# A fused Mamba-2 and mixture-of-experts layer on eight cores: constants made on VectorE and GpSimd, two small moves on ScalarE, and the input's second half on ScalarE's DMA queue

### Which function is being tuned?

```python
x = x + _layernorm(_L0_attn_ref(_layernorm(x), ...))   # a Mamba-2 block
x = x + _layernorm(_L0_ffn_ref(_layernorm(x), ...))    # 16 experts, top 4, and a shared expert
# _L0_attn_ref
zxbcdt = u @ W_in                                      # 256 x 1156
z, xBC, dt = jnp.split(zxbcdt, [D_INNER, D_INNER + CONV_DIM], axis=-1)
dt = jax.nn.softplus(dt + dt_bias)
xBC = jax.nn.silu(causal_dwconv(xBC, conv_w, conv_b))
x, B, C = jnp.split(xBC, [D_INNER, D_INNER + NGROUPS * D_STATE], axis=-1)
A = -jnp.exp(A_log)
y, _final = ssd(x * dt[..., None], A * dt, B, C, CHUNK)    # decays: exp of segment sums under a causal mask
yg = (y + x_flat * D_full) * jax.nn.silu(z)
y = yg * jax.lax.rsqrt(jnp.mean(yg * yg, axis=-1, keepdims=True) + EPS) * norm_w
return y @ W_out
```

### Which lines change?

- The constant `seg_hi[:, 0, :]` of ones is written by VectorE as its first instruction, no longer by GpSimd, and the warming matmuls use it as both operands and wait for it alone. One more warming matmul is put behind the inverse root of the first half.
- Identity, `causal` and `later` are made by GpSimd from the ones with `affine_select`; their three loads are gone.
- The second half of x is loaded on ScalarE's queue as its first instruction, not second on SyncE's queue. The load of `small` goes behind the scaling of tile 1, and what depends on it (`aneg`) behind the high part of W_in's part 2.
- The high part of W_in's part 0 is made by GpSimd, not ScalarE.
- On TensorE the second half of x is turned ahead of the product with the low weights. On GpSimd the masks of tile 0 come ahead of the scaling of W_out.

```diff
--- before.py
+++ after.py
@@ -27,7 +27,7 @@
 
 W_IN_PARTS = [slice(2 * D_INNER, W_IN_COLS), slice(D_INNER, 3 * D_INNER // 2), slice(3 * D_INNER // 2, 2 * D_INNER), slice(0, D_INNER)]
 X_PARTS, Z_PART = (1, 2), 3
-WARM_UP, MORE, FILL = 8, 2, 3
+WARM_UP, MORE, AT_ROOT, FILL = 8, 2, 1, 3
 
 
 ROUTED_CHUNKS = EXPERTS * I_MOE // P
@@ -167,7 +167,6 @@
 
         ident = alloc("ident", [P, P])
         causal = alloc("causal", [P, P])
-        later = alloc("later", [P, P])
         later_r = alloc("later_r", [P, P], F32R)
         ones = alloc("ones", [P, 1])
         rows_r = [alloc(f"rows_r{i}", [P, P], F32R) for i in range(2)]
@@ -316,17 +315,15 @@
                 return sem("w_lo_done_dve"), 1
             return sem("w_lo_done"), c + (c < DVE_LOW)
 
+        x_v = x.rearrange("(q p) d -> p q d", p=P)
         with nc.Block() as block:
             @block.sync
             def _(sp):
                 w_in_v = w_in.rearrange("(k p) n -> p k n", p=P)
-                x_v = x.rearrange("(q p) d -> p q d", p=P)
-
-                for i in range(2):
-                    sp.dma_start(x_in[:, steps_of(i), :], x_v[:, steps_of(i), :]).then_inc(sem(f"x_loaded{i}"), 16)
+
+                sp.dma_start(x_in[:, steps_of(0), :], x_v[:, steps_of(0), :]).then_inc(sem("x_loaded0"), 16)
                 for i, cols in enumerate(W_IN_PARTS):
                     sp.dma_start(win_raw[:, :, cols], w_in_v[:, :, cols]).then_inc(sem(f"win_loaded{i}"), 16)
-                sp.dma_start(causal[:], causal_d).then_inc(sem("causal_loaded"), 16)
                 sp.dma_start(w_o[:], w_out.rearrange("(h p) n -> p h n", p=P)).then_inc(sem("wo_loaded"), 16)
                 sp.dma_start(rw_raw[:], gates_w.rearrange("(k p) e -> p k e", p=P)).then_inc(sem("rw_loaded"), 16)
                 sp.dma_start(index[:], index_d).then_inc(sem("index_loaded"), 16)
@@ -369,7 +366,6 @@
 
             @block.gpsimd
             def _(pool):
-                nc.gpsimd.memset(f32(seg_hi[:, 0, :]), 1.0)
                 for i in range(2):
                     nc.gpsimd.memset(f32(rows_r[i][:]), 0.0)
                 nc.gpsimd.memset(power[:], -0.5)
@@ -381,6 +377,11 @@
                     last = nc.gpsimd.memset(f32(rows_r[i][:, i * STATE:(i + 1) * STATE]), 1.0)
                 last.then_inc(sem("constants_set"), 1)
                 pool.wait_ge(sem("constants_set"), 1)
+                pool.wait_ge(sem("first_set"), 1)
+                all_ones = f32(seg_hi[:, 0, 0:P])
+                nc.gpsimd.affine_select(ident[:], all_ones, [[-1, P]], ALU.is_equal, 0.0, base=0, channel_multiplier=1).then_inc(sem("ident_set"), 1)
+                nc.gpsimd.affine_select(causal[:], all_ones, [[1, P]], ALU.is_ge, 0.0, base=0, channel_multiplier=-1).then_inc(sem("causal_set"), 1)
+                nc.gpsimd.affine_select(later_r[:], all_ones, [[-1, P]], ALU.is_ge, 0.0, base=-1, channel_multiplier=1).then_inc(sem("later_r_done"), 1)
                 nc.gpsimd.memset(c_act[:], 0.0)
                 nc.gpsimd.memset(f32(comb_hi[:]), 0.0)
                 nc.gpsimd.memset(f32(comb_lo[:]), 0.0)
@@ -388,12 +389,21 @@
                 pool.wait_ge(sem("pads_set"), 1)
                 nc.gpsimd.memset(f32(first_expert[0:1, :]), 1.0)
 
+                def high_win_first():
+                    cols = W_IN_PARTS[0]
+                    pool.wait_ge(sem("win_loaded0"), 16)
+                    nc.gpsimd.tensor_copy(win_hi[:, :, cols], win_raw[:, :, cols]).then_inc(sem("win_hi_first"), 1)
+
                 def split_win(i):
                     cols = W_IN_PARTS[i]
-                    pool.wait_ge(sem("win_hi_done"), i + 1)
+                    if i == 0:
+                        pool.wait_ge(sem("win_hi_first"), 1)
+                    else:
+                        pool.wait_ge(sem("win_hi_done"), i)
                     nc.gpsimd.tensor_tensor(win_lo[:, :, cols], win_raw[:, :, cols], f32(win_hi[:, :, cols]), ALU.subtract).then_inc(sem("win_lo_done"), 1)
 
 
+                high_win_first()
                 for i in range(len(W_IN_PARTS)):
                     split_win(i)
                     if i == 0:
@@ -401,8 +411,6 @@
                         nc.gpsimd.tensor_copy(wdt_both[:, :, 0:HEADS], win_hi[:, :, DT_COL:])
                         nc.gpsimd.tensor_copy(wdt_both[:, :, HEADS:], win_lo[:, :, DT_COL:]).then_inc(sem("wdt_done"), 1)
 
-                pool.wait_ge(sem("later_loaded"), 16)
-                nc.gpsimd.tensor_copy(later_r[:], later[:]).then_inc(sem("later_r_done"), 1)
                 pool.wait_ge(sem("rw_loaded"), 16)
                 nc.gpsimd.tensor_copy(rw_hi, rw_raw[:]).then_inc(sem("rw_hi_done"), 1)
 
@@ -410,9 +418,9 @@
 
                     if q == 0:
                         pool.wait_ge(sem("a_lo_done"), 1)
-                        pool.wait_ge(sem("causal_loaded"), 16)
-
-                        pool.wait_ge(sem("warm"), 3)
+                        pool.wait_ge(sem("causal_set"), 1)
+
+                        pool.wait_ge(sem("warm"), 4)
                     for dst, part in ((seg_hi, a_hi), (seg_lo, a_lo)):
                         last = nc.gpsimd.tensor_tensor(by_head(dst[:, q, :]), causal[:].unsqueeze(1).to_broadcast([P, HEADS, P]), over(f32(part[:, heads_of(q)]), P), ALU.mult)
                     last.then_inc(sem("seg_built"), 1)
@@ -464,8 +472,9 @@
                     nc.gpsimd.tensor_tensor(rs2[:], ve2[:], power[:, 0:PAIR], ALU.pow).then_inc(sem("rs2_done"), 1)
                     pool.wait_ge(sem("xn2_even_done"), 2)
 
+                masks(0)
                 scale_w_o()
-                for q in range(QS):
+                for q in range(1, QS):
                     masks(q)
                 pool.wait_ge(sem("rw_hi_done"), 1)
                 nc.gpsimd.tensor_tensor(rw_lo, rw_raw[:], f32(rw_hi), ALU.subtract).then_inc(sem("rw_lo_done"), 1)
@@ -496,13 +505,8 @@
 
             @block.scalar
             def _(act):
-                act.dma_start(small[:], small_d).then_inc(sem("small_loaded"), 16)
-                act.dma_start(ident[:], ident_d).then_inc(sem("ident_loaded"), 16)
+                act.dma_start(x_in[:, steps_of(1), :], x_v[:, steps_of(1), :]).then_inc(sem("x_loaded1"), 16)
                 nc.scalar.preload_act_table_set("natural_log_exp_and_others")
-                act.wait_ge(sem("small_loaded"), 16)
-                nc.scalar.activation(aneg[:], alog_row, ACT.Exp).then_inc(sem("a_exp_done"), 1)
-                act.wait_ge(sem("a_exp_done"), 1)
-                nc.scalar.activation(aneg[:], aneg[:], ACT.Copy, scale=-1.0).then_inc(sem("dt_step"), 1)
 
                 def high_win(i):
                     cols = W_IN_PARTS[i]
@@ -529,14 +533,17 @@
 
                 in_scale(0)
                 scale_x_odd(0)
-                high_win(0)
+                act.dma_start(small[:], small_d).then_inc(sem("small_loaded"), 16)
                 high_x(0)
                 in_scale(1)
                 scale_x_odd(1)
                 high_win(1)
                 high_x(1)
-                act.dma_start(later[:], later_d).then_inc(sem("later_loaded"), 16)
                 high_win(2)
+                act.wait_ge(sem("small_loaded"), 16)
+                nc.scalar.activation(aneg[:], alog_row, ACT.Exp).then_inc(sem("a_exp_done"), 1)
+                act.wait_ge(sem("a_exp_done"), 1)
+                nc.scalar.activation(aneg[:], aneg[:], ACT.Copy, scale=-1.0).then_inc(sem("dt_step"), 1)
 
                 def conv_start(o, m):
 
@@ -758,6 +765,7 @@
 
             @block.vector
             def _(dve):
+                nc.vector.memset(f32(seg_hi[:, 0, :]), 1.0).then_inc(sem("first_set"), 1)
 
                 def in_stats(i):
                     dve.wait_ge(sem(f"x_loaded{i}"), 16)
@@ -829,7 +837,7 @@
                 for o, back in ((2, 1), (3, 1), (2, 2), (3, 2), (4, 1), (2, 3), (4, 2), (3, 3), (4, 3)):
                     older_tap(o, o - 1, back)
 
-                dve.wait_ge(sem("causal_loaded"), 16)
+                dve.wait_ge(sem("causal_set"), 1)
                 dve.wait_ge(sem("cb_filled"), 1)
                 nc.vector.tensor_tensor(cb[:], p_cb[:].rearrange("p (q l) -> p q l", q=QS), causal[:].unsqueeze(1).to_broadcast([P, QS, P]), ALU.mult).then_inc(sem("cb_done"), 1)
 
@@ -1174,14 +1182,16 @@
 
                 def keep_warm(n):
                     for i in range(n):
-                        last = nc.tensor.matmul(bank[7][:], rows_r[0][:], seg_hi[:, 0, :], start=True, stop=True)
+                        last = nc.tensor.matmul(bank[7][:], seg_hi[:, 0, 0:P], seg_hi[:, 0, :], start=True, stop=True)
                     last.then_inc(sem("warm"), 1)
 
-                pe.wait_ge(sem("constants_set"), 1)
+                pe.wait_ge(sem("first_set"), 1)
                 keep_warm(WARM_UP)
                 pe.wait_ge(sem("st0_done"), 1)
                 keep_warm(MORE)
-                pe.wait_ge(sem("ident_loaded"), 16)
+                pe.wait_ge(sem("rs0_done"), 1)
+                keep_warm(AT_ROOT)
```

(5 more changed lines are left out.)

### What does the profiler show before the change?

One profiled execution on the slowest core, in us unless ns is written; L12 is line 12 of the kernel. 1 busy time (PEld: TensorE's weight loads), 2 busy tenths in 40 slices (PEclk: granted clock), 3 DMA queues, 4 the chain that ended last, 5 costly groups with the idle time before them and its releaser, 6 DMA issues.

```text
span 174.1 us, 2929 instructions; the slowest of 8 cores (172.5 to 174.1 us)
## 1 busy us (share of the span) xinstructions
PE 166.6 (96%) x1031; PEld 146.7 (84%) x1031; DVE 105.9 (61%) x238; ACT 94.9 (55%) x178; POOL 85.2 (49%) x82
## 2 busy tenths in 40 slices
PE   5999999999999999999999999999999999999990
PEld 4587887888999899988888888888888888889980
DVE  0636996867667579564776654444444555546584
ACT  3467999988833553675446544444444444443341
POOL 8243999986935400274464444444444444440022
PEclk9999999999999999999999999999999999999997
DMA  3990160002422320038945898865555687120003
GB/s 110 186 260 14 25 250 0 2 2 59 128 62 88 104 80 0 4 128 163 294 149 154 195 136 182 159 224 160 164 155 145 151 150 171 66 60 4 2 0 121
DMA packets 11215, 19.61 MB, mean 113 GB/s; under 512 B 1840, under 2 KB 4784, under 8 KB 11200
## 3 DMA queue, kind: packets, MB, share of 16 engines
q1 hardware_dynamic: 10768, 19.27, 43.0%
q10 hardware_dynamic: 432, 0.15, 0.4%
HBM read 18.86 MB, written 0.56 MB: 112 GB/s over the span
## 4 chain that ended last, share of the span: by engine, by line
PE 88%; DVE 3%; DMA 2%; POOL 2%; issue 2%; ACT 1%; POOLq 0%; DVEq 0%; ACTq 0%
PE bank L1163 16%; PE bank L1164 16%; PE bank L1165 16%; PE bank L1498 6%; PE bank L1499 6%; PE bank L1500 6%; PE bank L1363 4%; DMA x_in<-in_x 2%; PE bank L1323 2%; PE bank L1308 1%; PE bank L1301 1%; PE bank L1207 1%; PE bank L1172 1%; POOL win_lo L442 1%; PE bank L1346 1%
## 5 line engine op out<-in xcount | busy, mean ns | idle before, releaser
L442 POOL TENSOR_TENSOR w_lo<-win_raw,w_hi 128x768 fp32r<-128x768 f32 x15 | 27.8, 1853 | 34.7 <-ACT w_hi L612 33.4
L705 ACT ACTIVATE seg_hi<-bank 128x512 fp32r<-128x512 f32 (+2 forms) x36 | 18.1, 503 | 48.3 <-DVE bank L1069 48.3
L442 POOL TENSOR_TENSOR win_lo<-win_raw,win_hi 128x768 fp32r<-128x768 f32 (+1 forms) x12 | 21.7, 1805 | 23.3 <-ACT win_hi L612 22.6
L1082 DVE TENSOR_TENSOR seg_lo<-bank,seg_hi 128x512 fp32r<-128x512 f32 (+1 forms) x34 | 19.8, 581 | 17.2 <-ACT seg_hi L705 16.9
L1066 DVE TENSOR_TENSOR weighted<-bank,spread 128x512 f32<-128x512 f32 (+1 forms) x24 | 15.5, 647 | 22.0 <-ACT bank L695 21.3
L1163 PE MATMUL bank<-xt_hi,win_hi 128*128 128x512 f32 (+1 forms) x78 | 27.9, 357 | 0.1
L1164 PE MATMUL bank<-xt_lo,win_hi 128*128 128x512 f32 (+1 forms) x78 | 27.5, 353 | 0.0
L1165 PE MATMUL bank<-xt_hi,win_lo 128*128 128x512 f32 (+1 forms) x78 | 27.5, 353 | 0.0
L1163 PE MATMUL bank<-xt_hi,w_hi 128*128 128x512 f32 (+1 forms) x72 | 25.7, 357 | 0.0
L1164 PE MATMUL bank<-xt_lo,w_hi 128*128 128x512 f32 (+1 forms) x72 | 25.2, 350 | 0.0
L1165 PE MATMUL bank<-xt_hi,w_lo 128*128 128x512 f32 (+1 forms) x72 | 25.2, 349 | 0.0
(11 more groups left out here) (225 smaller groups left out, 358.8 us busy)
## 6 DMA issues: line engine op xcount, KB each, us to landing
win_raw<-in_moe SPq DMA_DIRECT2D x27, 384.0 KB, 3.8
spread<-comb_scratch SPq DMA_DIRECT2D x7, 256.0 KB, 5.1
spread<-comb_scratch SPq DMA_DIRECT2D x4, 224.0 KB, 4.0
spread<-comb_scratch SPq DMA_DIRECT2D x4, 192.0 KB, 4.6
spread<-comb_scratch SPq DMA_DIRECT2D x4, 160.0 KB, 4.4
x_in<-in_x SPq DMA_DIRECT2D x2, 256.0 KB, 4.8
win_raw<-in_W_in SPq DMA_DIRECT2D x2, 256.0 KB, 7.0
win_raw<-in_W_in SPq DMA_DIRECT2D x1, 512.0 KB, 9.1
```

What stands on the lines that cost most here:

```text
L442: nc.gpsimd.tensor_tensor(w_lo[slot_of(c)][:, w_cols(c)], raw[c % RAW_SLOTS][:, w_cols(c)], f32(w_hi[slot_of(c)][:, w_cols(c)]), ALU.subtr ...
L705: nc.scalar.activation(h_hi[h_slot(s)][rows, cols], hidden_bank(s)[rows, cols], ACT.Copy).then_inc(sem("h_hi_done"), 1)
L1082: nc.vector.tensor_tensor(dst, hidden_bank(s)[rows, cols], f32(h_hi[h_slot(s)][rows, cols]), ALU.subtract).then_inc(sem("h_lo_done"), 1)
```

### How long did it take before?

| | before |
|---|---|
| time, median of 3 runs | 175.75 us (175.25 to 176.0) |
| the profiled execution's own time | 175.86 us |
| its span on the slowest core (core 0) | 174.1 us |
| spans of the 8 cores | 172.5 to 174.1 us |
| granted TensorE clock, mean of a core | 0.991 to 0.998 |
| PE busy | 166.6 us (96%) |
| DVE, ACT, POOL busy | 105.9, 94.9, 85.2 us |
| chain that ended last, share of PE | 88% |
| chain, share of the load of x | 2% |

### What did the forecast say?

TensorE, busy from the x columns' first matmul to the end, was taken as the bound, with core 0 slowest; 0.2 to 0.4 us certain plus about 0.5 from pace made 0.8 us, so 175.0 us, range 174.0 to 175.9.

### Did it help?

New time over old: 1.0111, so slower.

| | before | changed |
|---|---|---|
| time, median | 175.5 us (6 runs: five of 175.0 to 176.0, one of 195.0) | 177.51 us (176.93 to 178.0, 6 runs) |
| ratio to the kernel before, 95% interval | | 1.0111 (1.0082 to 1.0141) |
| profiled execution, its own time | 175.86 us | 177.96 us |
| slowest span | 174.1 us | 176.2 us |

The account below looks back on a forecast made before the run.

Parts of the forecast that it names:

- the new queue of the second half of x: Loading of x at the start: the move to ScalarE's queue had no cost in the sum, only in the way to slower.
- the rest of the kernel takes a fixed time from the first matmul of the x columns on: TensorE, x columns to end: busy almost without a break, so the change acts only by moving that first matmul, 13.48 us on core 0.
- `small` and the masks lie off the path: Load of `small`, masks and order on GpSimd: claimed to lie off the path, with no term in the sum.
- sending the halves side by side might make the first 0.5 to 1 us later, for 176.5 us: Load of x: first half later, early matmuls run out, pace stays low, about 176.5 us; slower given 0.09.
- an earlier constant brings the fast pace ahead of the transposes, worth 0.5 us in the sum: TensorE's start: VectorE's constant lets warming matmuls start about 0.9 us earlier, so transposes run faster; about 0.5 us gained.
- The "up to 1.5" of the forecast: Core 0's start: most it could gain from the faster pace, up to 1.5 us, the distance to core 3; half counted.
- the high weights on GpSimd and the new order of turning bring 0.2 to 0.4 us: Start of the x columns: weights on GpSimd gain 0.4 us on core 3, order of turning about 0.2 on core 0.

### Why was the prediction wrong?

The forecast was 175.0 us, 0.8 us less than before; the time rose 1.1% to 177.51 us. Two steps failed: that the late load of `small` (the table of conv taps, biases and A_log) lies off the path, and that the new queue of the second half of x costs nothing in the sum.

**The main cause.** Two loads were moved, and each stalls other cores; the time is that of the slowest of eight, so either alone brings the whole loss. With the second half of x sent beside the first, on a second queue, the first half was there only after 5.1 us on 16 of 32 cores in the four profiles of kernels that do so (the changed one, the same with `small` issued early, that one with 14 warming matmuls as well, and the kernel before with this part alone), and on none of 24 in the three that send one half after the other on one queue (latest 5.04). With `small` sent at 5.8 us instead of 0.7, it landed at 12.5 us, and in such kernels TensorE stood still for up to 1.84 us. With only the half of x put back the kernel took 1.0109 of the time before; with only `small` put early 1.0128; with both put back 0.9997 (0.9978 to 1.0017).

**That the rest of the kernel takes a fixed time from the first matmul of the x columns on**: right where no wait is left, 160.5 to 161.1 us. On the slowest core of the changed kernel the x columns started at 15.71 us, and 160.5 us from there make its span of 176.2.

**That `small` and the masks lie off the path**: wrong for `small`. Sent first it landed 2.1 to 3.6 us after its issue; in its new place, with the weight loads of SyncE's queue in flight, it took 5.0 to 7.5 us. On a core with an early x ScalarE needs it at about 11.3 us, ahead of the first conv and of the dt rows, which TensorE waits for. The slack that had been there, 0.8 us of ScalarE's idle time before the conv, was smaller than the lateness, for which ScalarE waited 1.2 to 2.6 us. On one core of the changed kernel, and on two with the half of x put back, a low clock came on top: the granted clock was 0.50 for 3.4 us after a gap of 1.52 us, and the stretch to the end was 163.4 us against 160.6 without a wait. For the masks and the order on GpSimd the step held: with both loads back nothing was lost.

**That sending the halves side by side might make the first 0.5 to 1 us later, for 176.5 us**: this was named as the way to the other side, with a chance of 0.09 for slower, and stood at nothing in the sum. It happened, and larger. The first statistics of the late cores start at 5.93 to 6.74 us, 0.9 to 1.7 us after the latest before and about 2.5 us after a usual core. The Trainium skill's page "DMA: Bandwidth & Descriptors", section "Issuing engines are not separate DMA queues", says that loads issued by several engines run on the same 16 DMA engines and interleave, so that a second issuer saves only issue time. The trace agrees: the two halves took 0.96 us to issue on SyncE, and half of that is all there was to gain. The second half had not been waited for, since ScalarE and VectorE came to it only after the first, and before the change it was in by 5.7 us on every core. The 16 increments that count the landing of the first half spread widely: on the slowest core the eighth came at 4.6 us, the fifteenth at 5.7, the last at 6.7; on an early one the eighth at 3.7 and the last at 3.9. A wait for the whole is a wait for the last.

What in the new order holds those last parts back was not separated. The move also sends the loads of W_in 0.44 us sooner (from 1.30 us instead of 1.74), and on the slowest core 739 KB had been moved by 6.0 us (summed from the rates of each microsecond), more than the 512 KB of both halves of x, while the last part of the first half was still out. The weights, and not only the second half, went ahead of it. A run with W_in's loads held back would tell.

**That an earlier constant brings the fast pace ahead of the transposes, worth 0.5 us in the sum**: it brought the start of warming 0.5 us forward (1.51 against 2.03) and not the 0.9 forecast, for VectorE's first instruction starts only at 0.97 and takes 0.48. On the late cores the same eight matmuls then ended at 5.3 us with nothing to follow for up to 2.25 us, and the four matmuls that turn the first half of x, the transposes, took 1.06 to 1.09 us instead of 0.63. With `small` early and 14 warming matmuls they were at 0.63 in spite of a late x, and from the first turning matmul to the x columns a late core took 4.83 us, where seven late cores with eight warming matmuls took 5.28 to 6.59. So pace is worth 0.4 to 1.8 us on a late core, and this change lost it there instead of gaining it. The "up to 1.5" of the forecast was misread as well: of the 1.5 us between the two cores compared, 0.73 was the later landing of x (5.04 against 4.31), which no pace gives back.

**That the high weights on GpSimd and the new order of turning bring 0.2 to 0.4 us**: borne out at the start of the x columns, not in the time; these parts were not measured one by one. With both loads back the x columns start at 11.36 to 11.76 us on all cores, against 11.54 to 13.48, and GpSimd's copy of the weights is no slower than ScalarE's (0.40 to 0.41 us against 0.41 to 0.43). On late cores the same move can cost: on the slowest core VectorE's scaling ran beside GpSimd's work on these weights and took 0.97 us in place of 0.41, which put the turning off by 0.5 us.

A gain on the usual cores was expected to show as a gain on the slowest, and the slowest had been read from one execution with a span of 174.1 us. In the 13 runs of the kernel before that were timed beside the experiments the slowest core had a median of 173.0 us; in the runs beside the changed kernel the median time of 175.5 us, less the 1.8 us between span and time, gives an estimate of 173.7. Nor does the stretch to the end stay the same to 0.1 us: it was 160.9 to 161.1 us with both loads back and 160.5 to 160.7 with `small` alone moved. TensorE takes 155.6 to 155.8 us from the first matmul of the x columns to its last in both; the difference comes behind VectorE's last instruction, where the last store of the output lands after 2.5 to 2.8 us in the one and 2.2 to 2.4 in the other. Why is open.

### What carries over to other kernels?

Here, moving the load that nobody waited for onto its own queue made the one that everybody waits for late: put it behind, not beside, and look at the landing of the urgent load on every core. A small table had a landing time that depended on what was in flight when it was sent, so a later place needs its slack checked against the landing of its new neighbours, not against its own of before. With eight cores, read every core's start: a change can leave five of eight no later than before and still lose, and a gain read off the slowest core of one profile may not be there in the next run.

### What did the runs show of the hardware?

- The 16 landing increments of one 256 KB load came within 0.5 us on an early core of the changed kernel (3.49 to 3.95) and over 2.6 us on a late one (4.14 to 6.71). Which core is late changes from kernel to kernel (0, 3, 5, 7 in the changed kernel; 1, 5, 7 and, less, 3 with `small` alone moved). What picks them is open.
- A gap in TensorE's work of 1.52 us, up to 14.8 us, was followed by 3.4 us at a granted clock of 0.50; gaps of 1.10 to 1.53 us on three other cores of the same kernel were not. With the half of x put back, the gaps of 1.82 and 1.84 us both were, and those of 0.41 to 1.21 us on the other six cores were not. Before the transposes the gaps of 1.45, 2.25 and 2.25 us on cores 0, 5 and 7 left the granted clock at 1.00, and the one of 2.24 us on core 3 was followed by 0.50 from 8.9 to 12.2 us; yet the transposes took 1.06 to 1.09 us on all four, so the slow pace early on does not show in the granted clock.
- VectorE's scaling of tile 0 takes 0.41 us on all sixteen cores where ScalarE makes the high weights. On core 5 of the changed kernel it starts as GpSimd's copy of W_in's part 0 ends, runs beside the subtraction behind it, and takes 0.97 us. On core 3 it starts well inside that subtraction, and both are only a little longer:

```profile
8.04 0.83 POOL L403 TENSOR_TENSOR win_lo<-win_raw,win_hi 128x264 fp32r<-128x264 f32 x1
...
8.54 0.47 DVE L789 TENSOR_SCALAR x_norm<-x_in,mv,rs 128x256 f32<-128x256 f32 x1 [0.28 <-ACT rs L522]
```

The Trainium skill's page "SBUF — State Buffer", section "Who interferes with whom", says that a `tensor_scalar` of VectorE can enter a mode that takes a port pair shared with GpSimd, and that one of the two then blocks. The 0.97 us on core 5 agrees with that; the 0.47 us on core 3 shows no block of the whole instruction.
